# Stack copies of an attention layer at other turns, those of batches 1 to 3 issued by GpSimd

### Which function is being tuned?

```python
def _L0_attn_ref(x, qkv_w, qkv_b, proj_w, proj_b):
    qkv = x @ qkv_w.T + qkv_b                      # (4, 1024, 3, 16, 8)
    ...
    q = q * cos + _rotate_half(q) * sin
    k = k * cos + _rotate_half(k) * sin
    attn = jnp.einsum('abhqd,abhkd->abhqk', q, k) * scale
    attn = jax.nn.softmax(attn, axis=-1)
    out = jnp.einsum('abhqk,bhkd->abhqd', attn, v)
    ...
    return out @ proj_w.T + proj_b

def _L0_ffn_ref(x, gate_w, expert_w):
    scores = jnp.einsum('bsh,eh->bse', x, gate_w)
    onehot = jax.nn.one_hot(jnp.argmax(scores, axis=-1), gate_w.shape[0], dtype=x.dtype)
    expert_out = jnp.einsum('bsh,efh->bsef', x, expert_w)
    return x + jnp.einsum('bsef,bse->bsf', expert_out, onehot)

x = x + _L0_attn_ref(_layernorm(x), ...)
x = x + _L0_ffn_ref(_layernorm(x), ...)
```

### What does the change do?

The 36 copies of each of the batches 1 to 3 are issued by GpSimd and no longer by SP. They come in three groups of 12: q for the first half of the queries, k, and q for the second half; in the order of turns of the batch before, batch 1 has k at turns 72 to 83 (one each), then both groups of q at 103 to 114 (two each); batches 2 and 3 have the first q at 40 to 51 (one each), k at 72 to 83, the second q at 103 to 108 (two each). The copies of batch 0 stay with SP. There is one semaphore for each batch in place of one for each buffer.

```diff
-        s_stack, s_stack0 = [sem("stack_loaded_even"), sem("stack_loaded_odd")], sem("first_stack_late_q_loaded")
+        s_stack, s_stack0 = [sem(f"stack_loaded_{b}") for b in range(B)], sem("first_stack_late_q_loaded")
...
-        LOAD_ORDER = [(qk, half, j, r) for qk, half in ((1, 0), (0, 0), (0, 1)) for j in range(PAIR) for r in range(len(Q_PARTS))]
+        LOAD_ORDER = [(qk, half, j, r) for qk, half in ((0, 0), (1, 0), (0, 1)) for j in range(PAIR) for r in range(len(Q_PARTS))]
...
+        def turn_of_copy(b, n):
+
+            group, at = divmod(n, EACH)
+            if group == 1:
+                first, each = 72, 1
+            elif b == 1:
+                first, each = (103, 109)[group // 2], 2
+            else:
+                first, each = ((40, 1), (103, 2))[group // 2]
+            return (b - 1) * BATCH_TURNS + first + at // each
...
# program of SP
-                    else:
-                        now = [t - turn_of("stack", b)]
...
-                        if b and at == 0:
-                            sp.wait_ge(s_lo, 4 * b)
-                            sp.wait_ge(s_sfree, S_AT["scores", (b - 1) * BATCH_TURNS - 1 if b > 1 else QUAD_TURNS - 1] + 1)
-                        load_stack(sp, b, at)
+                    load_stack(sp, 0, at)
...
# program of GpSimd, at the end of each turn
+                for b in range(1, B):
+                    for at in range(LOADS):
+                        if t == turn_of_copy(b, at):
+                            if at == EACH:
+                                pool.wait_ge(s_lo, 4 * b)
+                            if at in (0, EACH):
+                                pool.wait_ge(s_lo, 4 * b - 3)
+                                pool.wait_ge(s_sfree, S_AT["scores", (b - 1) * BATCH_TURNS - 1 if b > 1 else QUAD_TURNS - 1] + 1)
+                            load_stack(nc.gpsimd, b, at)
...
# program of TensorE
-                    pe.wait_ge(s_stack[par], stacked(b))
+                    pe.wait_ge(s_stack[b], stacked(b))
```

More of the change, by code:

```diff
@@ L76, in turn_of @@
     turns = {"load": (-104,), "stats": (-97, -95, -91, -89, -85, -81, -75, -73, -65), "root": (-63,), "xn": (-57, -45), "xt": (-51, -39, -5, -3),
-             "qk": (-37, -35, -19, -7, 13, 25, 27, 29), "turned": (-34, -6, 26, 30), "rope": (-31, 1, 33, 43), "split": (-13, 7, 39, 51), "v": (45, 57, 59, 61), "stack": (76,)}
+             "qk": (-37, -35, -19, -7, 13, 25, 27, 29), "turned": (-34, -6, 26, 30), "rope": (-31, 1, 33, 43), "split": (-13, 7, 39, 51), "v": (45, 57, 59, 61)}
     early = {("load", 0): 0, **{("stats", n): (4, 4, 5, 5, 7, 7, 8, 8, 9)[n] for n in range(TPB + 1)}, ("root", 0): 17, ("xn", 0): 18, ("xn", 1): 21,
@@ L338, in load_x0 @@
                 eng.dma_start(x_sb[c * BLOCK:(c + 1) * BLOCK, f * UT:(f + 1) * UT, :], x[0].rearrange("(r t c) d -> c r t d", r=BLOCK, c=2)[c, :, f * UT:(f + 1) * UT, :]).then_inc(s_x0[f], 16)
-        LOAD_ORDER = [(qk, half, j, r) for qk, half in ((1, 0), (0, 0), (0, 1)) for j in range(PAIR) for r in range(len(Q_PARTS))]
+        LOAD_ORDER = [(qk, half, j, r) for qk, half in ((0, 0), (1, 0), (0, 1)) for j in range(PAIR) for r in range(len(Q_PARTS))]
         EACH = PAIR * len(Q_PARTS)
         EARLY = EACH + EACH // 2
-        FIRST_ORDER = LOAD_ORDER[EACH:2 * EACH] + LOAD_ORDER[:EACH] + LOAD_ORDER[2 * EACH:]
         def load_stack(eng, b, n):
-            qk, half, j, r = LOAD_ORDER[n] if b else FIRST_ORDER[n]
+            qk, half, j, r = LOAD_ORDER[n]
             heads, rows = slice(j * ROW_TILE, (j + 1) * ROW_TILE), slice(j * ROW_TILE + r * HD, j * ROW_TILE + (r + 1) * HD)
             if qk:
-                eng.dma_start(k_st[rows, b % 2, :, :], split_sb[heads, 1, K_PARTS[r], :]).then_inc(s_stack[b % 2], 16)
+                eng.dma_start(k_st[rows, b % 2, :, :], split_sb[heads, 1, K_PARTS[r], :]).then_inc(s_stack[b], 16)
             else:
-                eng.dma_start(q_st[rows, b % 2, half, :, :], split_sb[heads, 0, Q_PARTS[r], half * HALF:(half + 1) * HALF]).then_inc(s_stack[b % 2] if b or not half else s_stack0, 16)
+                eng.dma_start(q_st[rows, b % 2, half, :, :], split_sb[heads, 0, Q_PARTS[r], half * HALF:(half + 1) * HALF]).then_inc(s_stack[b] if b or not half else s_stack0, 16)
+        def turn_of_copy(b, n):
[7 more added lines that the diff above has]
+            return (b - 1) * BATCH_TURNS + first + at // each
         def stacked(b):
-            return 16 * (LOADS * (b // 2 + 1) - (EACH if b % 2 == 0 else 0))
+            return 16 * (LOADS - (EACH if b == 0 else 0))
         def place_ones(eng, par):
@@ L459, in _ @@
                                     sp.dma_start(rc[to:to + ROW_TILE // 2, qk, 1, :], rc[of:of + ROW_TILE // 2, qk, 0, :]).then_inc(s_turned[qk], 16)
-                for b in range(B):
-                    if b == 0:
-                        now = [2 * t, 2 * t + 1] if t < EARLY // 2 else [EARLY + t - T_LATE_COPIES] if t >= T_LATE_COPIES else []
-                    else:
-                        now = [t - turn_of("stack", b)]
[L466 to L472, removed]
-                        if b and at == 0:
-                            sp.wait_ge(s_lo, 4 * b)
-                            sp.wait_ge(s_sfree, S_AT["scores", (b - 1) * BATCH_TURNS - 1 if b > 1 else QUAD_TURNS - 1] + 1)
-                        load_stack(sp, b, at)
+                now = [2 * t, 2 * t + 1] if t < EARLY // 2 else [EARLY + t - T_LATE_COPIES] if t >= T_LATE_COPIES else []
+                for at in now:
+                    if at >= LOADS:
+                        continue
+                    if at in (EACH, 2 * EACH):
+                        sp.wait_ge(s_hi1, at // EACH)
+                        sp.wait_ge(s_mid1, at // EACH)
+                        sp.wait_ge(s_lo1, at // EACH)
+                    load_stack(sp, 0, at)
             sp.wait_ge(t_out[0], 32 * (QUADS // 2))
@@ L560, in split @@
                 if n == 0:
-                    pool.wait_ge(s_stack[(b - 1) % 2], stacked(b - 1))
+                    pool.wait_ge(s_stack[b - 1], stacked(b - 1))
                     if b == 1:
```

### What does the profiler show before the change?

One profiled execution on the slowest core, in us unless ns is written; L12 is line 12 of the kernel. 1 busy time (PEld: TensorE's weight loads), 2 busy tenths in 40 slices (PEclk: granted clock), 3 DMA queues, 4 the chain that ended last, 5 costly groups with the idle time before them and its releaser, 6 DMA issues.

```text
span 806.8 us, 14548 instructions
## 1 busy us (share of the span) xinstructions
PE 764.4 (95%) x4970; PEld 261.2 (32%) x4972; DVE 698.0 (87%) x1338; ACT 596.4 (74%) x801; POOL 379.9 (47%) x525
## 2 busy tenths in 40 slices
PE   7889999999999999989999999999999999999995
PEld 3332232233333333323333333323233333333222
DVE  3888999989999999987999999998999999999405
ACT  2425788778887888877788888887887878877870
POOL 6442585354735764454554762343525242423430
PEclk9956999999999999998999999999999999999998
DMA  4325213442204013442201102353101010011100
GB/s 113 46 39 77 55 32 51 68 91 39 60 1 95 14 34 60 70 86 36 64 6 51 32 28 55 52 97 41 56 1 49 8 39 19 29 28 28 36 3 25
DMA packets 49209, 36.66 MB, mean 45 GB/s; under 512 B 20344, under 2 KB 42624, under 8 KB 49136
## 3 DMA queue, kind: packets, MB, share of 16 engines
q1 hardware_dynamic: 47946, 35.24, 22.1%
q10 hardware_dynamic: 1190, 0.49, 0.3%
HBM read 14.64 MB, written 2.40 MB: 21 GB/s over the span
## 4 chain that ended last, share of the span: by engine, by line
PE 78%; DVE 8%; issue 4%; DMA 4%; ACT 3%; POOL 2%; SPq 0%; ACTq 0%; DVEq 0%; POOLq 0%
PE ps_o L1264 27%; PE ps_m L1122 18%; PE ps_s L1138 15%; PE ps_s L1226 8%; DVE mx L999 6%; ACT prob L844 3%; PE ps_s L1200 2%; DMA k_st<-split_sb 1%; DMA den<-o_sb 1%; PE ps_s L1209 1%; PE ps_s L1037 1%; PE ps_m L1272 1%; PE ps_m L1100 1%; PE ps_m L1065 1%; POOL xn L543 1%
## 5 line engine op out<-in xcount | busy, mean ns | idle before, releaser
L999 DVE TENSOR_REDUCE mx<-ps_m 128x1 f32<-128x512 f32 x1024 | 636.6, 681 | 49.7 <-PE ps_m L1122 48.8
L844 ACT ACTIVATE prob<-ps_s 128x1024 f32<-128x1024 f32 x512 | 496.4, 1021 | 25.4 <-PE ps_s L1138 17.6
L1264 PE MATMUL ps_o<-prob,v_ring 128*32 128x512 f32 x2048 | 274.8, 609 | 0.1
L1122 PE MATMUL ps_m<-k_st,q_st 48*128 48x512 bf16 x1024 | 228.0, 394 | 16.8 <-DVE mx L999 13.8
L1138 PE MATMUL ps_s<-q_st,k_st 51*128 51x512 bf16 x1024 | 200.3, 387 | 7.2 <-DMA q_st<-ms_t 3.4
L1122 PEld LDWEIGHTS ps_m<-k_st,q_st 48*128 48x128 bf16 x1024 | 69.6, 93 | 291.4 <-DVE mx L999 245.2
L672 POOL TENSOR_TENSOR zm<-z_t,oh_bc 128x1024 f32<-128x1024 f32 x28 | 80.8, 2914 | 18.4 <-PE ps_s L1138 13.7
L830 ACT ACTIVATE e_sb<-ps_s 128x128 f32<-128x128 f32 x112 | 31.0, 277 | 71.0 <-PE ps_s L1226 69.9
L680 POOL TENSOR_TENSOR x<-x,e_sb 128x256 f32<-128x256 f32 x42 | 30.5, 727 | 112.1 <-ACT e_sb L830 109.9
L1226 PE MATMUL ps_s<-ew_t,zm 128*128 128x128 f32 x448 | 79.7, 300 | 1.2 <-POOL zm L672 1.2
L1138 PEld LDWEIGHTS ps_s<-q_st,k_st 51*128 51x128 bf16 x1024 | 50.1, 93 | 84.0 <-ACT prob L844 16.4
(11 more groups left out here) (133 smaller groups left out, 484.6 us busy)
## 6 DMA issues: line engine op xcount, KB each, us to landing
oh_bc<-max_rows SPq DMA_DIRECT2D x14, 512.0 KB, 3.7
q_st<-split_sb SPq DMA_DIRECT2D x96, 64.0 KB
k_st<-split_sb SPq DMA_DIRECT2D x48, 128.0 KB
rc<-rc SPq DMA_DIRECT2D x48, 64.0 KB, 2.0
xres<-in_L_attn_x SPq DMA_DIRECT2D x32, 64.0 KB, 2.3
out<-x SPq DMA_DIRECT2D x31, 64.0 KB, 2.1
a_raw<-o_sb SPq DMA_DIRECT2D x60, 32.0 KB
a_rden<-rden_t SPq DMA_DIRECT2D x15, 128.0 KB
```

The lines of the kernel that those rows point to most:

```text
L844: nc.scalar.activation(prob[:, s % SLOTS, :, :].rearrange("p a q -> p (a q)"), src[:, :], ACT.Exp, scale=SCALE).then_inc(s_sfree, 1)
L999: nc.vector.tensor_reduce(mx[:, hq % 2, j, a, tile, half_k:half_k + 1], src[:, :], AX.X, ALU.max).then_inc(s_mfree, 1)
L1122: mm(to[:, :], q_st[rows, par, half, 2 * hg + a, tile * P:(tile + 1) * P], k_st[rows, par, 2 * hg + a, half_k * HALF:(half_k + 1) * HALF], ...
L1264: ins = mm(ps_o[i * CG:(i + 1) * CG, :], v_ring[:, g % 2, tile, i, :], prob[:, (v + i // 2) % SLOTS, i % 2, :], start=tile == 0, stop=tile ...
```

### How fast was the old version?

| | before |
|---|---|
| median of 3 runs | 808.78 us |
| the profiled execution's own time | 808.65 us |
| its span in the profile | 806.8 us |
| mean granted clock of TensorE | 0.97 |
| TensorE busy | 764.4 us, 95% |
| VectorE busy | 698.0 us, 87% |
| ScalarE busy | 596.4 us, 74% |
| GpSimd busy | 379.9 us, 47% |
| queue of SP (q1) | 47946 packets, 35.24 MB, 22.1% of 16 engines |

### Faster or slower?

The kernel now needs 0.69% less time.

| | before | after |
|---|---|---|
| median | 808.72 us (20 runs, 804.2 to 812.93) | 802.80 us (20 runs, 800.24 to 806.42) |
| ratio of the two, 95% interval | | 0.9931, 0.9916 to 0.9945 |
| span of the profiled execution | 806.8 us | 801.9 us |
| its own time | 808.65 us | 803.75 us |

The changed kernel is 0.7% faster, some 5.9 us by the medians. Five lines of its page: GpSimd's busy time now holds the issue of its copies, and the copies have a queue of their own, q0.

What follows compares the result with a forecast made beforehand. It took TensorE to bound the stretch, except where it waits for transfers at a batch's edge. From 808.8 us it took 6 us regained and added 1 us for GpSimd, giving 803.8 us, between 797 and 818.

Steps and rivals of the forecast that it cites:

- SP's stack copies share its queue, and the DMA engines, with the small maxima rows: At a batch's edge, the claimed reason TensorE waits for a transfer: 2.16 us for the maxima rows at 360 us.
- in which SP issues little else: The turns to which 108 copies move out of SP's order; if the edges clear, up to 6.8 us come back.
- at a batch's edge: Where TensorE, otherwise busy nearly all the time at full clock, was said to wait for a transfer.
- The size of the gain: At the edges, up to 6.8 us could come back; 6 were counted, since the other transfers there remain.
- 4.8 us at the large stop: At 360 us, the wait and the clock's fall, 39 matmuls against 75, lose about 4.8 us of 10.
- about 2: At the same edge of batch 3, 8.80 us of 10 busy, with its neighbours about 2 us lost.
- The net forecast of 5 us: Whole kernel: 6 us back less 1 us charged, from 808.8 to 803.8 us.
- GpSimd's price: Each copy GpSimd issues was priced as SP's, 0.66 us; at that, k's copies fit its mid-quad gaps.
- its charge: 1 us in all for GpSimd's added time, with six-copy groups at two a turn 0.9 to 2.2 us late.
- The way to the other side: GpSimd pays over 1 us a copy; TensorE stops five times by 3 to 4 us: some 820 us; slower, chance 0.31.

### Why was the prediction right, and in which steps it was wrong?

The kernel went from 808.72 to 802.80 us (ratio 0.9931, interval 0.9916 to 0.9945); the prediction was 803.8 us, and it expected a gain.

**The main cause.** The maxima rows, small copies for which TensorE's softmax scores wait, were late because the stack copies (those that lay q and k of the next batch out in rows) stood before them in SP's order, at turns 76 to 111 of each batch. With the change the rows of one half left SP at 354.08 us, not at 359.31, which is 0.57 us and not 5.42 after TensorE had transposed their maxima; TensorE's wait of 2.16 us for them and the clock of 0.66 in the window behind it were both gone, and the stretch from half 12 to half 14 (the work has 32 halves of 16 turns, eight in a batch) took 44.97 us, not 50.33. That is 5.4 of the 7.8 us that TensorE won between halves 4 and 22; 1.1 and 1.6 us came from the same turns of the batches before and behind. In the first of these the late copy was another, that of the expert masks: it landed 3.3 us after its issue and no longer 7.7. It takes both parts of the change. With the new turns alone, SP issuing, the kernel took 806.01 us (ratio 0.9988, interval 0.9969 to 1.0006); with GpSimd alone, at the old turns, 809.70 us (1.0034).

**"SP's stack copies share its queue, and the DMA engines, with the small maxima rows": right, but two causes were left as one.** SP's time is one: tiny copies of 8 bytes a row, put back into SP's program at the old turns, brought a wait of 2.5 us and the clock of 0.66 back at half 13 in the profiled execution, though in the median that kernel kept most of the gain (ratio 0.9948, interval 0.9933 to 0.9964). The other two stops did not come back with them; that these need the bytes is what is left, and not shown by itself. k's bytes are the other cause. With k's 12 copies at turns 72 to 83 on SP, the maxima rows issued at 150.15 us took over 7 us to land, and the kernel kept no gain that can be measured (805.80 us, ratio 0.9992); with k's 36 copies on GpSimd and q's 72 on SP it kept all of it (801.61 us, 0.9942). The prediction's reason, that the copies go to turns "in which SP issues little else", would have had SP do as well as GpSimd. It overlooked that bytes are still under way long after their issue: the 12 copies were issued by 138.4 us, and the rows of 150.15 us still met them.

Why GpSimd's copies do less harm is shown only in part. When the rows of halves 4, 12 and 20 alone moved to a third queue, ScalarE's, those of half 4 landed after 5.45 us in place of 7.28, and the others after 6.19 and 6.76 in place of 6.18 and 6.79. So the place behind k in one queue explains 1.8 us at one of three places and nothing at two; against the 2.33 us in which the rows of half 13 landed in the kernel before, 3.1 us or more too many were left at each. k's copies issued by SP held a DMA share of 0.53 at 60 GB/s or so for some 24 us, and GpSimd's reached 1.02 and up to 137 GB/s and were landed 4.9 us after issue. The Trainium skill gives a rule that fits, in "DMA: Bandwidth & Descriptors", section "Why a DMA increments its semaphore by 16 and not by 1": a DMA uses the largest number of engines, at most 16, that divides the slowest dimension of both sides, the lowest-numbered ones when SP issues it, and from a moving start when GpSimd does. The source of a copy here has 64 rows and its destination 8, so by that rule SP's copies all go to the same 8 engines; the share of 0.53 agrees, and which engines they were no run here shows.

**The place: wrong.** The prediction put the stops "at a batch's edge". They were at turns 83 to 104 of 128, at the boundary of the third and fourth quad, where SP also has to store and fetch the softmax sums, stage the heads and load the residual. The copies' old turns, 76 to 111, lay across it. The sum was not harmed, as it was taken from the windows at the stop itself.

**The size of the gain: nearly right.** 4.8 us at the large stop was 5.4, "about 2" at the second was 1.6, and the stop of batch 1 was missed; there the kernel before waited 1.2 us for the masked tokens, and 1.1 us came back. The net forecast of 5 us compares with 5.9 us by the medians, which is closer than its terms were: up to half 31 TensorE had won 6.9 us and, counted from half 4, 7.8, as the large stop and GpSimd's charge were both off to the same side and one stop was missed. The end of the profiled execution, 2.0 us longer, took part of it back.

**GpSimd's price: right, and its charge too high.** It was taken from SP's 0.66 us for a copy and measured 0.58 to 0.59. Copies at one a turn fell into the gaps of 3.05 and 1.75 us before two steps and delayed them by 0.1 us or less. At two a turn in batch 1 they cost 0.3 us between halves 6 and 7 (22.96 us, against 22.64 with q on SP), where 1 us had been charged.

**The way to the other side: right in kind, too low in size.** The prediction held that over 1 us a copy would make it 820 us. With a second, tiny copy behind each, 1.16 us together, TensorE waited nine times for GpSimd, 6.2 us at most, and the kernel took 830.83 us. So the change pays at an issue price of 0.58 us and loses at 1.16; where between them it turns was not tried.

**What stays open.** That the number of DMA engines under k's copies, and not another difference of the two queues, sets how long the rows take wasn't tried: no copy was reshaped. One such difference is the pace of the issues: SP sent k's 12 copies out in one go of 7.9 us, GpSimd in the changed kernel over some 17 us (136.89 to 154.27 us), three at a time at most. Nor is it known in how many executions the large stop comes: the kernel with tiny copies took 803.49 us in the median, and its profiled execution, which had the stop and the fall of the clock, 806.18. The kernel before, too, has one profile alone, so its stop of 5.4 us is that of one execution, and the 5.9 us that the medians differ by are shown without it.

### What carries over to other kernels?

When bulk transfers and a small urgent one meet, count three things ahead of the urgent one: the issue time in its engine's program, the bytes ahead of it in its queue, and what share of the DMA engines the bulk keeps busy, and for how long after the last issue. Moving the bulk in time alone (ratio 0.9988) or to another engine alone (1.0034) gained nothing that could be measured here, both together 0.7%, and a third of the copies, with half of the bytes, on the other engine was enough. Before an engine takes issues, price them by a row, and lay them against the gap before each step of that engine which others wait for: at 0.58 us they fit in, at 1.16 us the kernel was 2.9% slower.

### What did the runs show of the hardware?

- GpSimd issued a copy of 64 or 128 KB from 64 partitions in 578 or 593 ns, about what SP takes (0.66 us in the kernel before), and a copy of 64 rows of 8 bytes in 542 ns: the bytes hardly count.
- 12 KB behind 1.5 MB in one queue landed 7.3 us after its issue, though the last of the bulk had been issued 12 us before it; in another queue beside the same bulk it still took 5.5 us, and at two other places 6.2 and 6.8 us in either queue.
- The same twelve copies ran at a DMA share of 0.53 and about 60 GB/s when SP issued them, and at up to 1.02 and 137 GB/s when GpSimd did.
- A stop of TensorE of about 2 us cost more than itself: the granted clock fell to 0.66 over the next window, and the stretch lost 5.4 us for a wait of 2.16. How long the clock stayed low differed: some 6 us at 0.50 after that wait, and about 3 us after one of 2.10 (with GpSimd at the old turns) and one of 2.61 us (k by SP, q by GpSimd). After waits of 1.20, 1.04 and 0.95 us for such rows it stayed at 1.00.
- The stretch behind the last maxima, the same work in all kernels, took 48.5 to 51.6 us in the profiled executions, so that about 3 us of a single execution's time say nothing of a change. In the changed kernel the granted clock was 0.61 and 0.67 in its last windows:

```profile
780.00:790.00 10.00, 7.44 (x23) 4.52 (x24) 6.62 (x26) 0.39 (x1) 1.68 (x3) 0.61 0.08 21
790.00:800.00 10.00, 6.46 (x8) 1.98 (x7) 5.01 (x20) 0.00 (x0) 0.00 (x0) 0.67 0.05 14
```
